# Graph layer with residual and norm: the mirrored half of the far shells added by an accumulating transfer

**Profile.** The page is one execution under the profiler, slowest core; times in us unless marked ns, Lnnn a source line. Parts: engine busy times, 40 slices in busy tenths (PEclk is TensorE's granted clock), DMA queues, the critical chain, the costliest instruction groups (busy, mean ns, idle before and its releaser), DMA issues. The chain is left out here.

```text
span 102.1 us, 1194 instructions; the slowest of 8 cores (100.6 to 102.1 us)
## 1 busy us (share of the span) xinstructions
PE 67.1 (66%) x348; PEld 54.6 (53%) x348; DVE 70.2 (69%) x143; ACT 54.9 (54%) x135; POOL 41.7 (41%) x50
## 2 busy tenths in 40 slices
PE   0030076079979691598867889897999999995000
PEld 0010055059748380486646667785888888993000
DVE  0060291692987947988979999999788540299980
ACT  5020027427474782628456496567765422788970
POOL 6000180980978957432433513443221130037760
PEclk9999999999999999669999999999999999999855
DMA  1989999999999999999999999999700000000145
GB/s 40 276 226 277 277 324 282 286 380 260 371 285 304 309 303 313 359 335 309 306 332 342 277 365 339 326 300 305 246 24 0 0 0 0 6 0 0 51 155 206
DMA packets 6054, 23.21 MB, mean 227 GB/s; under 512 B 672, under 2 KB 1312, under 8 KB 4896
## 3 DMA queue, kind: packets, MB, share of 16 engines
q1 hardware_dynamic: 6048, 23.14, 71.7%
HBM read 22.09 MB, written 1.05 MB: 227 GB/s over the span
## 5 line engine op out<-in xcount | busy, mean ns | idle before, releaser
L583 PE MATMUL psum<-S_hi,xh 128*128 128x512 f32 (+1 forms) x80 | 30.9, 386 | 6.3 <-DVE xl L414 5.8
L257 POOL TENSOR_TENSOR d<-degree,mhalf 128x1 f32<-128x1 f32 x16 | 16.1, 1006 | 35.9 <-DVE degree L469 26.3
L583 PE MATMUL psum<-S_lo,xh 128*128 128x512 f32 (+1 forms) x80 | 28.3, 354 | 0.0
L583 PE MATMUL psum<-S_hi,xl 128*128 128x512 f32 (+1 forms) x80 | 28.3, 354 | 0.0
L583 PEld LDWEIGHTS psum<-S_hi,xh 128*128 128x128 f32 x80 | 15.5, 194 | 9.9 <-DVE xl L414 8.2
L321 ACT ACTIVATE xh<-X,d 128x512 fp32r<-128x512 f32 x16 | 11.6, 723 | 13.1 <-issue 8.1
L553 PE MATMUL psum<-ident,far_sum 128*128 128x128 f32 x48 | 10.0, 355 | 12.0 <-DVE far_sum L436 11.1
L583 PEld LDWEIGHTS psum<-S_hi,xl 128*128 128x128 f32 x80 | 15.4, 192 | 2.2
L583 PEld LDWEIGHTS psum<-S_lo,xh 128*128 128x128 f32 x80 | 15.6, 195 | 1.7
L414 DVE SCALAR_TENSOR_TENSOR xl<-X,d,xh 128x512 fp32r<-128x512 f32 x16 | 14.0, 875 | 2.1 <-ACT xh L321 2.1
L553 PEld LDWEIGHTS psum<-ident,far_sum 128*128 128x128 f32 x48 | 7.1, 181 | 14.6 <-DVE far_sum L436 13.1
(11 more groups left out here) (43 smaller groups left out, 73.8 us busy)
## 6 DMA issues: line engine op xcount, KB each, us to landing
shells<-in_adj SPq DMA_DIRECT2D x5, 1536.0 KB, 11.0
X<-in_x SPq DMA_DIRECT2D x16, 256.0 KB, 11.8
shells<-in_adj SPq DMA_DIRECT2D x1, 1408.0 KB, 15.1
shells<-in_adj SPq DMA_DIRECT2D x1, 1280.0 KB, 14.2
shells<-in_adj SPq DMA_DIRECT2D x1, 1152.0 KB, 9.6
shells<-in_adj SPq DMA_DIRECT2D x2, 512.0 KB, 7.5
shells<-in_adj SPq DMA_DIRECT2D x1, 1024.0 KB, 13.0
shells<-in_adj SPq DMA_DIRECT2D x1, 896.0 KB, 11.1
```

Source lines behind the costliest of these rows:

```text
L257: pool.tensor_tensor(d[:, k:k + 1], degree[:, k:k + 1], mhalf[:, 0:1], ALU.pow).then_inc(d_ready, 1)
L583: last = pe.matmul(Y[u], xs[:, m % XRING, b * F:(b + 1) * F], S[:, m, t0 * P:t1 * P], start=(m == 0 and i == 0), stop=(m == T - 1 and i == 2))
```

**Timings so far.**

| | us |
|---|---|
| time, median of 2 runs | 103.58 (103.42 to 103.73) |
| time of the profiled execution | 103.86 |
| its span, slowest core (1) | 102.1 |
| spans of the 8 cores | 100.6 to 102.1 |
| busy: PE / PEld | 67.1 / 54.6 |
| busy: DVE | 70.2 |
| busy: ACT | 54.9 |
| busy: POOL | 41.7 |
| read from HBM | 22.09 MB |

**Task.**

```python
# x: (8, 2048, 128) f32, adj: (2048, 2048) f32, W: (128, 128) f32
def _L0_gnn_ref(H, W, A):
    HW = jnp.einsum('bnf,fo->bno', H, W)
    A_norm = jax.nn.relu((A + A.T) * 0.5)
    D = jnp.sum(A_norm, axis=1)
    D_safe = jnp.where(D > 0, D, 1.0)
    d_inv_sqrt = jnp.where(D > 0, D_safe ** (-0.5), 0.0)
    DAD = d_inv_sqrt[:, None] * A_norm * d_inv_sqrt[None, :]
    L_norm = jnp.eye(N, dtype=H.dtype) - DAD
    out = jnp.einsum('nm,bmo->bno', L_norm, HW)
    return jax.nn.relu(out)
x = _layernorm(x + _L0_gnn_ref(x, L0_gnn_W, adj), axis=-1)
```

**Patch.** The plain half of each far shell is loaded through SyncE's queue as before, and its place in the ring is now only that half. When it has landed, GpSimd issues a transfer from HBM that adds the mirrored half onto it in SBUF. It issues those of shells 4 and 5 first, and that of shell k + 2 ahead of the root of tile k. ScalarE's relu waits for this transfer. VectorE's additions of the far shells are gone, and the host packs the two halves of a far shell one after the other instead of side by side in each row.

```diff
--- before.py
+++ after.py
@@ -33,6 +33,7 @@
 TRING = 3
 XRING = 6
 AHEAD = 2
+ADD_AHEAD = 2
 X_PROMPT = 8
 X_LATE = 13
 LATE = 12
@@ -48,8 +49,14 @@
     return [near, [(j, k, False) for j in range(OWN, T)] + [(k, j, True) for j in range(OWN, T)]]
 
 
+def shell_blocks(k, T, OWN):
+
+    return [half for part in shell_parts(k, T, OWN)
+            for half in ([part[:T - k], part[T - k:]] if k >= OWN else [part])]
+
+
 def shell_sizes(T, OWN):
-    return [sum(len(part) for part in shell_parts(k, T, OWN)) for k in range(T)]
+    return [T - k if k >= OWN else sum(len(part) for part in shell_parts(k, T, OWN)) for k in range(T)]
 
 
 def ring_places(sizes, room):
@@ -149,11 +156,11 @@
         w_in = sem("w_in")
         x_in = [sem(f"x{k}_in") for k in range(T)]
         shell_in = [[sem(f"shell{k}_in{part}") for part in range(1 + (k < OWN))] for k in range(T)]
+        mirror_in = [sem(f"mirror{k}_in") for k in range(OWN, T)]
         consts = sem("consts")
         table_loaded = sem("table_loaded")
         t_ready = sem("t_ready")
         own_added = sem("own_added")
-        row_added = sem("row_added")
         far_added = sem("far_added")
         far_added_pool = sem("far_added_pool")
         own_copied = sem("own_copied")
@@ -227,10 +234,12 @@
                         sp.wait_ge(v_ready, old - OWN + 1)
                 start = places[k]
                 for part, s in zip(shell_parts(k, T, OWN), shell_in[k]):
+                    if k >= OWN:
+                        part = part[:T - k]
                     block_of = adj[at * P * P:(at + len(part)) * P * P].rearrange("(p c) -> p c", p=P)
                     sp.dma_start(shells[:, start * P:(start + len(part)) * P], block_of).then_inc(s, 16)
                     start += len(part)
-                    at += len(part)
+                    at += len(part) * (2 if k >= OWN else 1)
                 for m in x_after[k]:
                     sp.dma_start(X[:, m], x[m]).then_inc(x_in[m], 16)
             sp.dma_start(Wsb[:, :], W).then_inc(w_in, 16)
@@ -277,6 +286,13 @@
                 pool.tensor_tensor(diag[:, k % 2], diag_relu[:, k % 2], diag_degree[:, :], ALU.subtract)\
                     .then_inc(diag_ready, 1)
 
+            def mirror_added(k):
+
+                at = sum(len(part) for i in range(k) for part in shell_parts(i, T, OWN)) + T - k
+                block_of = adj[at * P * P:(at + T - k) * P * P].rearrange("(p c) -> p c", p=P)
+                pool.wait_ge(shell_in[k][0], 16)
+                pool.dma_start(far_row(k), block_of, accum_op=ALU.add).then_inc(mirror_in[k - OWN], 16)
+
             for k in range(T):
                 if 1 <= k <= OWN:
                     inverse_root(k - 1)
@@ -292,7 +308,12 @@
 
                     pool.wait_ge(d_ready, OWN)
                     pool.tensor_scalar(d_neg[:, :], d[:, 0:OWN], -1.0, None, ALU.mult).then_inc(d_neg_ready, 1)
+                if k == OWN:
+                    for j in range(OWN, OWN + ADD_AHEAD):
+                        mirror_added(j)
                 if k >= OWN:
+                    if k + ADD_AHEAD < T:
+                        mirror_added(k + ADD_AHEAD)
                     inverse_root(k)
 
             def deviation(u):
@@ -360,7 +381,7 @@
                         x_hi(k - 1)
                     if k == OWN:
                         diag_hi(k - 1)
-                    act.wait_ge(row_added, k - OWN + 1)
+                    act.wait_ge(mirror_in[k - OWN], 16)
                     act.activation(far_row(k), far_row(k), ACT.Relu, accum_out=row_part[:, k, 1:2])\
                        .then_inc(relu_done, 1)
                     if k >= LATE:
@@ -443,10 +464,6 @@
                     dve.wait_ge(t_ready, batch_of["own", k] + 1)
                     dve.tensor_copy(own_sum[:, k + 1:OWN, cols(k)], by_tile(in_psum(("own", k))[:, 0:n * P]))\
                        .then_inc(own_copied, 1)
-
-            def far_sums(k):
-                dve.wait_ge(shell_in[k][0], 16)
-                dve.tensor_tensor(far_row(k), far_row(k), tiles(k, k, k, True, T - k), ALU.add).then_inc(row_added, 1)
 
             def degree_sum(k):
 
@@ -495,7 +512,6 @@
                     if k == OWN:
                         degree_sum(k - 1)
                         row_lo(k)
-                    far_sums(k)
                     if k == OWN:
                         diag_lo(k - 1)
                     if k < T - 1:
@@ -657,7 +673,7 @@
             packed[rows] = np.concatenate(
                 [np.concatenate([adj_tiles[order[i], :, order[j], :].T if transposed else adj_tiles[order[i], :, order[j], :]
                                  for i, j, transposed in part], axis=1).reshape(-1)
-                 for k in range(T) for part in shell_parts(k, T, OWN)])
+                 for k in range(T) for part in shell_blocks(k, T, OWN)])
         in_maps.append({
             "in_x": np.ascontiguousarray(x_tiles[group * NB:(group + 1) * NB][:, order].transpose(1, 2, 0, 3)),
             "in_adj": packed[rows], "in_W": W})
```

**Outcome.** The edit cost 7.9% of the run time.

| | before | after |
|---|---|---|
| time, median | 103.58 us | 111.95 us (111.71 to 112.19) |
| ratio, 95% interval | | 1.079 (1.071 to 1.087) |
| span of the slowest core (1 in both) | 102.1 us | 109.9 us |
| DVE busy | 70.2 us | 59.4 us |
| POOL busy | 41.7 us | 51.8 us |

The account below looks back on a forecast made before the run. Transfers, together with VectorE, were taken to set the pace until about 73 us, then TensorE's backlog. Accumulating would end the load near 89 us and the products 9 us later: 103.6 + 9 - 2 gives 110.5 us, range 100 to 121 us.

Parts of the forecast that it names:

- 103.6 + 9 - 2: Whole kernel: time before, plus products ending 9 us later, less 2 us for shorter shells landing sooner; given as 110.5 us.
- Accumulating costs about twice a plain transfer: Mirrored-half transfers: 5.1 MB take 16 us plainly, about twice that accumulating, as two reads go to each write.
- The load ends 16 us later, at 89 us: End of all transfers: accumulating 78 tiles moves it from 73 us to about 73 + 16 = 89 us.
- 6.6 us behind the last addition: Kernel's end: degree, root, scaled x and last products follow the last addition for 6.6 us, so products end near 96 us.
- The shorter shells leave the ring more room and land sooner, 2 us back: Far-shell loads in the ring: shorter shells land sooner and take back 2 us of the 9 us delay.
- The additions are worth 3 to 5 us: VectorE's twelve additions, 12.2 us, in the chain starving TensorE: removing them, with nothing added, would gain 3 to 5 us.
- GpSimd's issue may add a little in the first far shells: GpSimd's issue waits, ahead of each root, for a shell two places on; that may add a little, without a size.
- The way to the other side: Accumulating transfers cost engines no more than plain; load ends near 73 us, TensorE's gaps close, time is 99.5 us.

**Why the prediction was right in its time and wrong in its reason.**

**The size and the direction were right, at 110.5 us (103.6 + 9 - 2 is 110.6) against 111.95 us measured, but for the size that was luck: the reason was mostly not the right one.** The forecast let the load end later, because adding transfers need more engine time, and hung the end of the kernel on the last shell. In the traces the loss is made at the first far shell, and the extra engine time is worth 1 to 2 us.

**The main cause is that each far shell's mirrored half became a second transfer, in a second queue, that GpSimd issues late: only when the first half has landed, and behind work of its own.** Four variants part the loss (times beside ratios to the kernel before):

| | us | ratio |
|---|---|---|
| no additions, one queue | 102.24 | 0.984 (0.979 to 0.989) |
| mirrored halves through GpSimd's queue, plain, into a place of their own, issued without waiting for the plain half | 107.1 | 1.030 (1.021 to 1.039) |
| the same, but over the landed plain half, so issued behind it, in the shorter ring | 110.99 | 1.074 (1.065 to 1.082) |
| the same, adding: the changed kernel | 111.95 | 1.079 (1.071 to 1.087) |

The first three leave the sum of the far halves out. So the second queue, with its order of bytes and GpSimd's issuing, costs 4.9 us, issuing behind the landed half 3.9 us (this step also changes the ring's layout and moves the issues in GpSimd's program, and these weren't parted), and adding in place of writing 1.0 us, which the intervals do not tell from nothing (2 us by the median span of the eight cores). The first two steps are 8.8 of the 9.7 us between the first row and the last. By the ratios, each against the kernel before on the same chip, the three steps are 4.6, 4.4 and 0.5 points. The additions taken from VectorE give back 1.5 us.

**How it works, in the changed kernel's trace.** The plain half of shell 4 was issued at 21.7 us and landed at 33.3 us. GpSimd, which first had the root and the diagonal of tile 3 to do, issued the addition at 38.3 us. By then SyncE's queue, whose shells had become half as long in the ring, held later shells, up to shell 12, and x. It had the engines to itself for 2.7 us more and most of the next 3 us (1.67 MB, against 0.10 MB of the new queue). The half landed 11.1 us after its issue. ScalarE stood for 10.9 us and TensorE for 11.2 us. The first column sum came 8.2 us late (53.0 for 44.8 us), the last product 7.6 us late (94.2 for 86.6 us).

**Why next to nothing of it was given back.** From the first column sum to the last product TensorE took 41.8 us before, 41.2 us after, and 41.7 us without any additions. By the medians of the eight cores, to the end of the last product, it is 41.7, 40.8 and 41.9 us, and 40.2 us with plain writes in place of adding. It got faster by 1.5 us at most, so a delay ahead of that sum goes nearly whole to the end. TensorE's clock adds to it: the granted clock on the slowest core was 0.83 in 40 to 50 us before, and 0.81 and 0.68 in 40 to 50 and 50 to 60 us after. Behind its 11.2 us pause the first 128x512 matmuls started 0.43 us apart (54.03 and 54.46 us), those from 56.5 us on 0.23 us: the level of 1.2 GHz, then that of 2.4 GHz. Before, the stretch at the lower level lay ahead of the first column sum (starts at 43.95 and 44.38 us) and was over by 45.4 us.

Point by point:

- **Accumulating costs about twice a plain transfer: nearly right.** The adding queue took 27.0 us of all 16 engines for 5.11 MB, plain writes through the same queue 15.6 us: 1.7 times. The forecast had 32 us for 16. The trace's single packets of 6144 bytes have medians of 478 ns adding and 234 ns plain, the latter in either queue: 2.0 times. The Trainium skill, page "Collectives: The Full Stack", section "The bandwidth ceiling: the fold count and why AG ≠ RS ≠ AR", puts the halved rate of a reduce-scatter, beside an all-gather, down to the two source reads that its add needs. The ratio of these packets, 2.0, agrees with that; the reads themselves no trace here shows.
- **The load ends 16 us later, at 89 us: the step that failed.** All queues together took 82.6 us of 16 engines in place of 73.2 us, 9.4 us more and not 16, and the slices of nine tenths or more end at 76.9 us in place of 71.5 us. More than that, this end wasn't what was waited for: of ScalarE's 11.4 us of waiting for mirrored halves, 0.5 us lay behind the first. With plain writes, 11.4 us of engine time were saved, the full slices ended at 65.9 us, and the time fell by 1 us only. It was an argument from a busy share of nine tenths, and that share doesn't say which transfer is waited for.
- **6.6 us behind the last addition: not the bound either.** TensorE had a backlog: its last unbroken run began at 79.2 us, before the last mirrored half landed at 84.3 us, and ended at 94.2 us.
- **The shorter shells leave the ring more room and land sooner, 2 us back: not seen.** The plain half of shell 4, 768 KB, took 11.6 us to land, where shells of 1536 KB took 11.0 us before, and the transfers of x took 15.5 us in place of 11.8 us (medians). The room in the ring let SyncE's queue run ahead, and the first mirrored half came behind what it had queued.
- **The additions are worth 3 to 5 us: too much.** Without them, and with nothing else changed, the kernel took 102.24 us, 1.5 us less. The gaps for the scaled x did not turn into time; that gain is no more than the first addition, 1.8 us long, which lies ahead of the first column sum.
- **GpSimd's issue may add a little in the first far shells: the right place, wrong size.** It was put last and worth little, but the first far shell was the whole of the loss. A price for it stood in the profile of the kernel before: the medians from issue to landing of its shells were 7.5 to 15.1 us, with the engines always busy. A transfer that is issued only when it is nearly due is late by something of that size.
- **The way to the other side** had adding cost no more than a plain transfer, and then 99.5 us. With plain writes in place of the adding ones, which makes just that true, the kernel took 111.0 us, though its full slices ended 5.6 us sooner than before the change. Whichever price adding had, the kernel would have been slower.

The single repairs each moved the wait instead of removing it. With VectorE adding the first two far shells, the first relu was on time, but GpSimd stood 5.8 us for shell 6 ahead of a root that was due, and the time was 109.66 us. With the first addition issued 3.4 us earlier, ScalarE stood 2.1 us for shell 8, whose plain half GpSimd had first had to wait for (2.65 us), and the time was 111.28 us. A hold of SyncE's queue to shells no more than three ahead of the landed additions made 118.52 us: the halves then came one trip behind the other. What the order of bytes alone would give, restored without such a hold, wasn't shown, nor what additions issued more than two shells ahead would give.

**What to carry to other kernels.**

Where the transfer queue is always busy, a transfer that can be issued only after another one has landed is paid with the time from issue to landing that the page shows (here 11 us), not with its bytes; compare that time with the lead at which it can be issued. Ask what is waited for first in the stage, not when the load ends. And before an operation is moved to another engine, take the time of the kernel with the operation left out: here that bounded the gain at 1.5 us.

**What the runs showed of the hardware.**

- A second queue does not get its share at once. GpSimd's issue of three transfers began at 38.3 us, each taking 0.9 to 1.0 us on GpSimd; the queue's first bytes moved after 42 us, and from 41 to 44 us it had 18.9% of the engines against 83.1%. On all eight cores of the changed kernel it moved nothing in the first 4 us after the start of the issue, with plain writes next to nothing, and in the fifth it had 6 to 26% of the engines with adding and 19 to 37% with plain writes. Part of this is the trip itself: the addition of the last shell but one, 128 KB, issued at 79.45 us with nothing but the end of the addition before it on the engines, moved its first bytes at 81.0 us and landed after 3.1 us. How much of the rest is the queue ahead and how much the size of the first transfers wasn't parted. The Trainium skill, page "DMA: Bandwidth & Descriptors", section "Queues, rings and completion order", says that each engine takes the queues by turns, a packet at a time. Both queues do move side by side here, but not in equal parts.
- The adding queue with 96.8% of the engines ran at 196 GB/s (1.08 MB in 5.5 us), SyncE's plain one with 97.1% at 320 GB/s.
- GpSimd's issue of a single adding transfer mostly took 0.86 to 0.89 us, of a plain one 0.57 to 0.59 us; the twelve adding ones were 11.6 us of GpSimd's time, the twelve plain ones 7.0 us.
